# The experts' second layer by expert and 128 columns, and a combination in four row groups with one bank each

### What is the reference?

```python
# B, N, D = 16, 64, 512;  E = 16 experts, S = 16 slots each, H = 128
xn = layernorm(x)
logits = einsum('bnd,des->bnes', l2norm(xn) * scale, l2norm(mu))
dispatch = softmax(logits, axis=1)                    # over the tokens
combine = softmax(logits.reshape(B, N, E * S), -1)    # over all slots
slot_in = einsum('bnd,bnes->besd', xn, dispatch)
h = gelu(einsum('besd,edh->besh', slot_in, w1) + b1)
slot_out = einsum('besh,ehd->besd', h, w2) + b2
x = x + einsum('besd,bnes->bnd', slot_out, combine)
```

### Which lines change?

The second layer no longer goes by tile and column quarters. For each half of the batches (four tiles, 128 columns) and each expert, one product of 128 columns makes the slot outputs of eight batches, so there are 32 steps, each with one bank of four in turn. The bias comes as 16 broadcast tiles, loaded over the first layer's weights once each expert is done with them. In a step the combination takes 32 rows for each of the half's four tiles: four products, each from its own row group into its own bank, three times over. The rows of an expert are permuted (by `j ^ k`) so that the four tiles always sit in different row groups; the permutation is made where the first layer's activation is written and where the combination weights are scaled. The four banks collect a whole half. Then VectorE finishes two of them, and ScalarE copies the other two for GpSimd to add x. Of four low parts VectorE now makes one and GpSimd three. TensorE runs the second layer three steps ahead of the combination.

```diff
+        def split(ap):
+            return ap.rearrange("p g (k l) s -> p g k l s", k=2)
+
+        def exchanged(ap, j):
+
+            ap = split(ap)
+            ap = ap[:, :, ::-1, :, :] if j & 2 else ap
+            return ap[:, :, :, ::-1, :] if j & 1 else ap
+
...
-                        pool.tensor_scalar(c_bd[t % 2][q, :, :, b, :].rearrange("p g e s -> p (g e) s"),
-                                           ce[t % 2][q, :, :, :].rearrange("p g e s -> p (g e) s"),
+                        pool.tensor_scalar(split(c_bd[t % 2][q, :, :, b, :]), exchanged(ce[t % 2][q, :, :, :], t % 4),
                                            crec[q, t:t + 1], None, ALU.mult).then_inc(cbd_ready, 1)
...
-    b2x = M2
+    HALF = T // 2
+    b2b = [over(f"b2b{e}", [P, D], "WR", e, F32) for e in range(E)]
     Hs = [over("Hs0", [P, E // 2, B * SL], "LG", 0, F32), sb("Hs1", [P, E // 2, B * SL])]
     so = [over(f"so{i}", [P, D], "SI", i, F32) for i in range(NSO)]
     so_hi = [over(f"so_hi{i}", [P, D], "SI", NSO + i) for i in range(NSO)]
     so_lo = [over(f"so_lo{i}", [P, D], "SI", 2 * NSO + i) for i in range(NSO)]
-    fin = [over(f"fin{u}", [P, D], "SI", 3 * NSO + u, F32)[:, :] for u in range(2)]
+    fin = [over(f"fin{u}", [P, D], "SI", 3 * NSO + u, F32) for u in range(HALF)]
+    part = [over(f"part{u}", [P, D], "SI", 3 * NSO + HALF + u, F32) for u in range(2)]
     h_done = sem("h_done")
     h_ready = sem("h_ready")
     so_done = sem("so_done")
     so_ready = sem("so_ready")
     so_hi_ready = sem("so_hi_ready")
-    so_lo_ready = sem("so_lo_ready")
-    last_lo_ready = sem("last_lo_ready")
+    so_lo_ready = [sem("so_lo_ready_pool"), sem("so_lo_ready_dve")]
     y_done = sem("y_done")
-    fin_ready = sem("fin_ready")
+    part_ready = sem("part_ready")
+    fin_ready = [sem("fin_ready_dve"), sem("fin_ready_pool")]
+    b2g_loaded = [sem(f"b2_loaded{g}") for g in range(EG)]
+    NSLOT = 2 * E
+    LAG = 3
+    def wait_low(eng, n):
+        if n % 4 == 3:
+            eng.wait_ge(so_lo_ready[1], n // 4 + 1)
+        else:
+            eng.wait_ge(so_lo_ready[0], 3 * (n // 4) + n % 4 + 1)
     def low_outputs(eng, n, ready):
...
         eng.tensor_tensor(so_lo[n % NSO][:, :], so[n % NSO][:, :], so_hi[n % NSO][:, :].bitcast(F32),
                           ALU.subtract).then_inc(ready, 1)
+    def finish_parts(pool, h):
+        for u in range(2):
+            j = 2 * u + 1
+            pool.wait_ge(part_ready, 2 * h + u + 1)
+            if h:
+                pool.wait_ge(stored[1], 32)
+            pool.tensor_tensor(fin[j][:, :], part[u][:, :], X[:, HALF * h + j, :], ALU.add).then_inc(fin_ready[1], 1)
+    def blocks(ap):
+        return ap.rearrange("p (h k l w) -> p h k l w", h=2, k=2, l=2)
+    def exchanged_tiles(ap, k):
+        ap = blocks(ap)
+        ap = ap[:, :, ::-1, :, :] if k & 2 else ap
+        return ap[:, :, :, ::-1, :] if k & 1 else ap
     with nc.Block() as block:
         @block.sync
         def _(sp):
             sp.dma_start(W2[0], w2[:, 0:8, :]).then_inc(w2_loaded, 16)
-            for g in range(EG):
-                sp.dma_start(b2x[:, g, :], bass.AP(a["b2"].tensor, 4 * g * D, [[D, 4], [0, 32], [1, D]])
-                             ).then_inc(b2_loaded, 16)
-            for t in range(T):
-                sp.wait_ge(fin_ready, t + 1)
-                sp.dma_start(out[t * P:(t + 1) * P, :], fin[t % 2]).then_inc(stored[t % 2], 16)
+            for e in range(E):
+                sp.wait_ge(h_done, e + 1)
+                sp.dma_start(b2b[e][:, :], a["b2"][e:e + 1].broadcast_to([P, D])).then_inc(b2g_loaded[e // 4], 16)
+            for h in range(2):
+                for j in (0, 2, 1, 3):
+                    sp.wait_ge(fin_ready[j % 2], 2 * h + j // 2 + 1)
+                    sp.dma_start(out[(HALF * h + j) * P:(HALF * h + j + 1) * P, :], fin[j][:, :]
+                                 ).then_inc(stored[j % 2], 16)
             for u in range(2):
-                sp.wait_ge(stored[u], 16 * T // 2)
+                sp.wait_ge(stored[u], 16 * HALF)
         @block.tensor
         def _(pe):
...
                                      start=(c == 0), stop=(c == NC - 1))
                 last.then_inc(h_done, 1)
             pe.wait_ge(w2_loaded, 32)
-            pe.wait_ge(h_ready, E)
-            def slot_outputs(t):
-                for g in range(EG):
-                    if t:
-                        pe.wait_ge(so_ready, EG * (t - 1) + g + 1)
-                    for k in range(4):
-                        e = 4 * g + k
-                        last = pe.matmul(bank[g][32 * k:32 * k + 32, :], Hs[e // 8][:, e % 8, 32 * t:32 * t + 32],
-                                         W2[e // 8][:, e % 8, :], start=True, stop=True)
-                    last.then_inc(so_done, 1)
-            def combine(t):
-                if t >= 2:
-                    pe.wait_ge(fin_ready, t - 1)
-                for g in range(EG):
-                    n = EG * t + g
-                    pe.wait_ge(so_hi_ready, n + 1)
-                    pe.matmul(bank[4 + t % 2][:, :], combT_hi[:, t, g, :], so_hi[n % NSO][:, :],
-                              start=(g == 0), stop=False)
-                    pe.matmul(bank[4 + t % 2][:, :], combT_lo[:, t, g, :], so_hi[n % NSO][:, :],
-                              start=False, stop=False)
-                    if t < T - 1:
-                        pe.wait_ge(so_lo_ready, n + 1)
-                    else:
-                        pe.wait_ge(last_lo_ready, g + 1)
-                    pe.matmul(bank[4 + t % 2][:, :], combT_hi[:, t, g, :], so_lo[n % NSO][:, :],
-                              start=False, stop=(g == EG - 1)).then_inc(y_done, 1)
-            for t in range(T + 1):
-                if t < T:
-                    slot_outputs(t)
-                if t:
-                    combine(t - 1)
+            def slot_outputs(n):
+                h, e = n // E, n % E
+                if h == 0:
+                    pe.wait_ge(h_ready, e + 1)
+                if n >= 4:
+                    pe.wait_ge(so_ready, n - 3)
+                pe.matmul(bank[4 + n % 4][:, :], Hs[e // 8][:, e % 8, h * P:(h + 1) * P], W2[e // 8][:, e % 8, :],
+                          start=True, stop=True).then_inc(so_done, 1)
+            def combine(n):
+                h, e = n // E, n % E
+                g, k = e // 4, e % 4
+                if e == 0:
+                    pe.wait_ge(h_ready, E)
+                    if h:
+                        for u in range(2):
+                            pe.wait_ge(fin_ready[u], 2)
+                        pe.wait_ge(part_ready, 2)
+                if n:
+                    pe.wait_ge(y_done, n)
+                pe.wait_ge(so_hi_ready, n + 1)
+                def part_of(weights, outputs, first=False, last=False):
+                    for j in range(4):
+                        rows = slice(32 * (j ^ k), 32 * (j ^ k) + 32)
+                        ins = pe.matmul(bank[j][:, :], weights[rows, HALF * h + j, g, :], outputs[rows, :],
+                                        start=first, stop=last)
+                    return ins
+                part_of(combT_hi, so_hi[n % NSO], first=(e == 0))
+                part_of(combT_lo, so_hi[n % NSO])
+                wait_low(pe, n)
+                part_of(combT_hi, so_lo[n % NSO], last=(e == E - 1)).then_inc(y_done, 1)
+            for n in range(NSLOT + LAG):
+                if n < NSLOT:
+                    slot_outputs(n)
+                if n >= LAG:
+                    combine(n - LAG)
         @block.gpsimd
         def _(pool):
-            for n in range(EG * (T - 1)):
-                low_outputs(pool, n, so_lo_ready)
+            for h in range(2):
+                for n in range(E * h, E * h + E):
+                    if n % 4 != 3:
+                        low_outputs(pool, n, so_lo_ready[0])
+                    if n == E * h + LAG - 1 and h:
+                        finish_parts(pool, 0)
+            finish_parts(pool, 1)
         @block.scalar
         def _(act):
+            def parts(h):
+                act.wait_ge(y_done, E * (h + 1))
+                for u in range(2):
+                    if h:
+                        act.wait_ge(fin_ready[1], u + 1)
+                    act.activation(part[u][:, :], bank[2 * u + 1][:, :], ACT.Copy).then_inc(part_ready, 1)
             act.wait_ge(b1_loaded, 16)
             for e in range(E):
                 act.wait_ge(h_done, e + 1)
-                act.activation(Hs[e // 8][:, e % 8, :], bank[e % 4][:, 0:B * SL], ACT.Gelu, bias=b1c[:, e:e + 1]
-                               ).then_inc(h_ready, 1)
-            for n in range(EG * T):
+                act.activation(blocks(Hs[e // 8][:, e % 8, :]), exchanged_tiles(bank[e % 4][:, 0:B * SL], e % 4), ACT.Gelu,
+                               bias=b1c[:, e:e + 1]).then_inc(h_ready, 1)
+            for n in range(NSLOT):
                 act.wait_ge(so_ready, n + 1)
                 if n >= NSO:
```

(44 more changed lines are left out.)

### Where does the old version spend its time?

One profiled execution on the slowest core, in us unless ns is written; L12 is line 12 of the kernel. 1 busy time (PEld: TensorE's weight loads), 2 busy tenths in 40 slices (PEclk: granted clock), 3 DMA queues, 4 the chain that ended last, 5 costly groups with the idle time before them and its releaser, 6 DMA issues. The chain is left out here.

```text
span 514.7 us, 9292 instructions
## 1 busy us (share of the span) xinstructions
PE 459.9 (89%) x3720; PEld 316.1 (61%) x3720; DVE 263.1 (51%) x558; ACT 180.0 (35%) x364; POOL 171.1 (33%) x150
## 2 busy tenths in 40 slices
PE   5999988999998899999988879777995978999997
PEld 2476764433336697877766767655774657864444
DVE  3838123433335854323456778479575782015555
ACT  0405142322334523222220335552243675234332
POOL 0004342242202637000700334156653450017773
PEclk9989999999999999999999789989799799999999
DMA  8991043679965000055697575072002204200111
GB/s 259 323 402 58 1 167 160 279 308 420 387 240 185 1 1 0 1 139 145 174 333 186 157 185 167 3 282 128 1 1 76 89 0 141 106 0 22 42 42 63
DMA packets 23229, 72.99 MB, mean 142 GB/s; under 512 B 2321, under 2 KB 3857, under 8 KB 19729
## 3 DMA queue, kind: packets, MB, share of 16 engines
q1 hardware_dynamic: 23184, 72.38, 40.7%
HBM read 60.84 MB, written 11.53 MB: 141 GB/s over the span
## 5 line engine op out<-in xcount | busy, mean ns | idle before, releaser
L1775 POOL TENSOR_TENSOR so_lo<-so,so_hi 128x512 fp32r<-128x512 f32 x28 | 35.2, 1289 | 46.1 <-ACT so_hi L1853 46.1
L1866 DVE TENSOR_TENSOR so<-bank,M 128x512 f32<-128x512 f32 x32 | 22.1, 691 | 39.0 <-PE bank L1810 35.3
L1208 POOL TENSOR_TENSOR sc<-sc,hsmax 128x512 f32<-128x512 f32 x16 | 16.7, 1042 | 54.3 <-DVE hsmax L1298 54.3
L1853 ACT ACTIVATE so_hi<-so 128x512 fp32r<-128x512 f32 x32 | 20.1, 632 | 30.3 <-DVE so L1866 22.0
L606 POOL TENSOR_SCALAR mask_bias<-mask 128x512 f32<-128x512 uint8 x8 | 11.9, 1491 | 52.8 <-DVE sm L703 38.2
L661 PE MATMUL bank<-ctx,probT 128*64 128x512 f32 x128 | 29.2, 598 | 0.0
L1798 PE MATMUL bank<-SI,WR 128*128 128x256 f32 x128 | 27.9, 380 | 1.4 <-PEq L1611 1.4
L1798 PEld LDWEIGHTS bank<-SI,WR 128*128 128x128 f32 x128 | 24.2, 190 | 5.0 <-issue 1.8
L1089 DVE COPY qp<-bank 128x288 f32<-128x288 f32 x32 | 13.2, 455 | 21.5 <-PE bank L980 18.4
L1152 ACT ACTIVATE qp<-bank 128x288 f32<-128x288 f32 x32 | 12.0, 434 | 31.7 <-PE bank L980 26.1
L1453 PE MATMUL bank<-MU,XNT 128*128 128x256 f32 x64 | 17.3, 418 | 6.4 <-ACT XNT L1504 4.0
(11 more groups left out here) (245 smaller groups left out, 1100.7 us busy)
## 6 DMA issues: line engine op xcount, KB each, us to landing
ctx<-in_ctx SPq DMA_DIRECT2D x16, 1024.0 KB, 9.7
ctxTw<-in_ctxT SPq DMA_DIRECT2D x6, 1024.0 KB, 9.9
scr_c2p<-qp SPq DMA_DIRECT2D x8, 576.0 KB, 4.0
scr_p2c<-qp SPq DMA_DIRECT2D x8, 576.0 KB, 7.1
ctxT<-in_ctxT SPq DMA_DIRECT2D x4, 1024.0 KB, 10.7
c2p<-scr_c2p SPq DMA_DIRECT2D x8, 512.0 KB, 4.0
p2c<-scr_p2c SPq DMA_DIRECT2D x16, 256.0 KB, 5.0
WR<-in_w SPq DMA_DIRECT2D x1, 4096.0 KB, 15.6
```

The costliest lines, as they stand in the source:

```text
L1208: pool.tensor_tensor(pairs, pairs, smax[t % 2][:, 8 * k:8 * k + 8].unsqueeze(2).broadcast_to([P, 8, S]), ALU.subtract).then_inc(shifted, 1)
L1775: eng.tensor_tensor(so_lo[n % NSO][:, :], so[n % NSO][:, :], so_hi[n % NSO][:, :].bitcast(F32), ALU.subtract).then_inc(ready, 1)
L1853: act.activation(so_hi[n % NSO][:, :], so[n % NSO][:, :], ACT.Copy).then_inc(so_hi_ready, 1)
L1866: dve.tensor_tensor(so[n % NSO][:, :], bank[g][:, :], b2x[:, g, :], ALU.add).then_inc(so_ready, 1)
```

### How long did it take before?

| what | before |
|---|---|
| median of three runs | 517.52 us (515.29 to 523.49) |
| profiled execution, its span | 516.5 us, 514.7 us |
| TensorE busy, whole span | 459.9 us (89%) |
| TensorE busy, 459 to 512 us | 52.25 of 53.00 us, granted clock 1.00 |
| VectorE, ScalarE, GpSimd busy there | 30.15, 20.14, 35.17 us |

### Faster or slower?

New time over old: 1.0339, so slower.

| what | before | after |
|---|---|---|
| median | 518.17 us of four runs | 533.42 us of four runs (531.37 to 535.65) |
| ratio, with its 95% interval | | 1.0339 (1.0283 to 1.0395) |
| profiled execution, its span | 516.5 us, 514.7 us | 533.28 us, 531.5 us |
| TensorE busy, whole span | 459.9 us (89%) | 471.7 us (89%) |

The account below looks back on a forecast made before the run. From the first expert layer on, TensorE was taken to set the end. 517.5 + 8 (layout changes) + 2.5 (half-way) + 2.5 (end) - 0.6 (earlier start) = 530 us, range 520 to 545.

Parts of the forecast that it names:

- The streamed columns cost the same as before: Second layer on TensorE: 0.86 us per full f32 product, 32 of them 27.6 us, against 8 x 3.57 before.
- Four row groups run together at 0.23 us: Combination on TensorE: 384 products of 32 rows, four at a time, so a slot costs 3 x 0.23 = 0.70 us.
- the pessimistic outcomes: Combination: row groups taking turns at 0.23 us each add 67 us, two at a time 22 us; no separate chance given.
- Changing layouts costs 0.33 us a pair, 24 more pairs 8 us: TensorE between second layer and combination: eight pairs become 32, read as draining, 24 x 0.33 = 8 us more.
- At half-way TensorE loses 2.5 us: All four banks fill together: TensorE waits about 3.4 us for copies and additions, one slot hides 0.9, 2.5 more.
- At the end 2.5 us: After the last sums: the same 3.4 us stand where one addition of 0.69 did, 2.5 us more.
- Starting earlier wins 0.6 us: An earlier start was claimed to save 0.6 us; the forecast says no more about it.
- The rival that the layout changes would cost nothing: Second layer and combination: four short loads hide under the stream, then 522 us; no separate chance given.

### Why was the prediction right, and where it was too low?

The forecast was slower, 530 us in a range of 520 to 545. The time was 533.42 against 518.17 us, a ratio of 1.0339. **The main cause is that TensorE changes the layout of its array, between the full products of the second layer and the combination's four row groups, 29 times there and 28 times back, at about 0.4 us a pair; the kernel before had 7 such pairs between column groups and full products.** A step is one slot output of the second layer and one part of the combination. With the combination's 32-row products replaced by 128-row ones (which leaves out the sum over the right rows), and order, waits and number formats kept, the step fell from 1.95 to 1.56 us and the kernel took 522.1 us, 11.3 less. And the kernel before, with its own products but interleaved four times as finely, took 525.3 against 516.9 us beside it. The second cause is the point at half-way where all four result banks must be emptied: it cost 5.9 us.

- *The streamed columns cost the same as before.* Right. One f32 product of 128 columns is 0.86 us; a step in one layout is 0.86 + 0.70 = 1.56 us, and 32 of them 49.9 us, which is also the work of the kernel before (52.30 us with its seven pairs).
- *Four row groups run together at 0.23 us.* Right: successive fours start 0.23 us apart in the trace after, as successive single products of 128 rows did before. So the pessimistic outcomes (groups two at a time, +22 us, or one after another, +67 us) did not come. The row of before that the forecast leant on was thin support: 17 products of 72 columns in 0.77 us show some overlap and not that four groups keep pace with one full product. The Trainium skill, "TensorE: Matmul & The Clock Gate", Part 3 on packing small matmuls, gives a measured speedup of 3.07 for four row tiles of 32 rows and 512 columns. In this trace four such products take as long as one of 128 rows while fours follow fours; with the seams at its two ends, a burst of three fours takes 0.90 us for 0.70 of work, 4 x 0.70 / 0.90 = 3.1 times.
- *Changing layouts costs 0.33 us a pair, 24 more pairs 8 us.* The mechanism was right, the size a little low. With row groups a pair costs 1.95 - 1.56 = 0.39 to 0.41 us, and 29 of them 11.5 us; less the 52.30 - 49.9 = 2.4 us of before that is 9.1 us more. The count was off too: the last two tiles of the kernel before, and the last three steps of the kernel after, are combined in a row, so 7 pairs became 29 and not 8 pairs 32. That 8 came so near 9.1 is partly luck, as the pairs were counted too high (24 for 22) and priced too low. The Trainium skill, "TensorEngine Tiling (Array Packing)", Tiling Modes, says that changing the tiling mode, not just the tile, drains TensorE. The traces agree: the seam stands on both sides of the changes (0.11 us at the start of the row groups, 0.10 at their end and 0.20 within the full product), and is gone when the layout stays.
- *At half-way TensorE loses 2.5 us.* This is the term that was most mis-sized; it was 5.9. The stall itself was 3.43 us, because GpSimd had to make a low part (1.27 us) before its two additions (2.45 us), and the forecast began with the additions. And the slow clock behind the stall was not foreseen: four stretches took 1.65 + 2.00 + 1.58 + 1.13 = 6.36 us where two steps at full clock take 3.90, so 2.46 us more. With the wait at half-way taken out (which leaves out the halves' separate results), the kernel took 528.1 us, 5.3 less, and the granted clock stayed at 1.00.
- *At the end 2.5 us.* The additions and stores grew by 2.5 us (3.2 to 5.7), as said. Left out was that the last three combinations, with no slot output between them, each wait for the one before: they start 1.04 us apart where 0.70 is work, 1.0 us in all. With 128-row products they start 1.02 us apart, so this is the wait and not a change of layout.
- *Starting earlier wins 0.6 us.* It won 0.7.

Together: 9.1 + 5.9 + 2.5 + 1.0 - 0.7 - 0.9 (the earlier start of the whole phase, which nothing ties to the change) = 16.9 us, against 16.8 between the spans. The forecast was 12.4 more, so it was low by about 4 us, most of it at half-way. The rival that the layout changes would cost nothing, 522 us, is out. That the run without the changes measured 522.1 does not speak for it: that run takes away the changes of the kernel before as well and keeps the larger loss at half-way, so the same number is chance.

These are two of the last three combinations of the kernel after (timeline of all engines; start us, us), where no slot output hides the wait from one to the next, and the additions behind them:

```profile
522.71 0.50 PE L1866 MATMUL bank<-so_hi,combT_hi 32*128 32x512 f32 x4
...
523.75 0.51 PE L1866 MATMUL bank<-so_hi,combT_hi 32*128 32x512 f32 x4
...
525.81 1.29 DVE L1921 TENSOR_TENSOR fin<-bank,X 128x512 f32<-128x512 f32 x2 [1.95 <-PE bank L1866]
525.81 1.09 ACT L1898 ACTIVATE part<-bank 128x512 f32<-128x512 f32 x2 [2.68 <-PE bank L1866]
526.48 2.49 POOL L1802 TENSOR_TENSOR fin<-part,X 128x512 f32<-128x512 f32 x2 [3.94 <-ACT part L1898]
```

### What carries over to other kernels?

When the streamed columns are the same before and after, count how often TensorE changes between full products, column groups and row groups: each pair cost 0.33 to 0.41 us here, so long runs in one layout are worth more than an even interleaving. A point at which all result banks must be emptied at once is to be costed with the work already queued on the engine that empties them. If that leaves TensorE idle as long as here (3.43 us), a stretch at the lower clock may follow, which here cost another 2.5 us.

### What was not expected of the hardware?

- After 3.43 us without work the granted clock was 0.50 for about 5 us of full work (495.8 to 500.9 us), TensorE's level of 1.2 GHz, and then near 1.00. With the combination in 128-row products and the wait kept, a stall of 3.83 us was followed by a slow stretch too (a clock of 0.58 from 491.3 to 495.8 us); with the wait removed the clock stayed at 1.00.
- A change from f32 to fp32r products and back costs nothing that shows, as long as the layout stays: 0.86 + 0.70 us a step with both in turn.
- The forecast assumed this on thin support, and the trace bore it out: four products of 32 rows into four banks take as long as one of 128 rows, 0.23 us, even with 512 columns each and fp32r operands.
